# Latent attention: dividing the values by sums from a product with ones, and another order of the work

## What was changed

The exponents are no longer summed by ScalarE, and VectorE no longer scales the probabilities. Behind the product with the values TensorE does one of the same shape with ones in place of the values, into the other half of the same bank, so each sum stands once for each of 64 rows. VectorE inverts these 128 x 256 sums and multiplies the values by them on the way out of PSUM. The queries come in four fills of two head pairs instead of two of four; the folds of the output weights, scores and transposes are in another order on TensorE, two of these folds are evacuated by VectorE, and the `keep_busy` ahead of the transposes is gone. The diff, cut:

```diff
@@ latent_fills: which PSUM bank each fill takes, in order
-    v = [[((6, 0)[n % 2], ("latent", "v", n))] for n in range(ITEMS)]
-    order = s[0] + s[1] + [(6, ("fold", "out", 1))] + t[0] + s[2] + [(7, ("fold", "out", 2))]
-    order += v[0] + s[3] + t[1] + [(7, ("fold", "out", 3))] + v[1] + t[2] + t[3] + v[2] + v[3]
-    return order + [(7, ("latent", "y", 0))]
+    v = [[((6, 1)[n % 2], ("latent", "v", n))] for n in range(ITEMS)]
+    q = [[((6, 5)[n % 2], ("latent", "q", n))] for n in range(ITEMS)]
+    f = [[(7, ("fold", "out", n))] for n in range(ITEMS)]
+    order = q[0] + q[1] + s[0] + q[2] + s[1] + q[3] + f[0] + s[2] + t[0] + f[1] + s[3] + t[1] + f[2] + v[0]
+    order += t[2] + [(0, ("latent", "y", 0))] + v[1] + f[3] + t[3] + v[2] + v[3]
+    return order
...
@@ ScalarE
                         last = act.activation(PR[:, n, k * S:(k + 1) * S], PS[:, bank, i * S:(i + 1) * S], ACT.Exp,
-                                              bias=NM[:, n, k:k + 1], scale=RS[:, :],
-                                              accum_out=DEN[:, n, k:k + 1])
+                                              bias=NM[:, n, k:k + 1], scale=RS[:, :])
...
-                def values_out(n):
-                    evacuate(("latent", "v", n), (OT[:, n % 2, :], lambda ps: ps[:, 0:2 * P]))
-
+                def queries_out(n):
+                    evacuate(("latent", "q", n),
+                             (qT[:, 2 * n:2 * n + 2, :], lambda ps: ps[:, 0:2 * P].rearrange("p (i s) -> p i s", i=2)))
+
+                queries_out(0)
+                queries_out(1)
                 exponents(0)
+                queries_out(2)
+                queries_out(3)
+                output_weights_out(0)
+                exponents(1)
                 output_weights_out(1)
                 turned_out("latent", 0, 0)
-                exponents(1)
-                output_weights_out(2)
-                values_out(0)
                 exponents(2)
                 turned_out("latent", 1, 0)
-                output_weights_out(3)
                 exponents(3)
-                values_out(1)
                 turned_out("latent", 2, 0)
-                turned_out("latent", 2, 1)
                 turned_out("latent", 3, 0)
-                values_out(2)
-                values_out(3)
...
@@ VectorE
-            def scale(n):
-
-                link(inverse("latent", n))
-                rows = PR[:, n, :].rearrange("p (k s) -> p k s", k=HG)
-                dve.tensor_tensor(rows, rows, DEN[:, n, :].unsqueeze(2).to_broadcast([P, HG, S]), ALU.mult) \
-                    .then_inc(probs_ready, 1)
...
+            def output_weights_out(n):
+                bank = wait_filled(dve, "fold", "out", n)
+                dve.tensor_copy(PM[:, 2 * n:2 * n + 2, :], PS[:, bank, :].rearrange("p (i d) -> p i d", i=2)) \
+                    .then_inc(drained[bank], 1)
+
+            def latent_values_out(n):
+                bank = wait_filled(dve, "latent", "v", n)
+                link(dve.reciprocal(gated[:, 0:2 * P], PS[:, bank, 2 * P:4 * P]))
+                dve.tensor_tensor(OT[:, n % 2, :], PS[:, bank, 0:2 * P], gated[:, 0:2 * P], ALU.mult) \
+                    .then_inc(drained[bank], 1)
...
             maxima(0, halves=2)
             maxima(1)
-            scale(0)
+            maxima(2)
+            turned_out("latent", 0, 1)
             signs(2)
-            turned_out("latent", 0, 1)
-            maxima(2)
-            scale(1)
-            signs(3)
             maxima(3)
             turned_out("latent", 1, 1)
-            scale(2)
-            scale(3)
+            latent_values_out(0)
+            signs(3)
+            output_weights_out(2)
+            turned_out("latent", 2, 1)
+            latent_values_out(1)
+            output_weights_out(3)
+            latent_values_out(2)
             turned_out("latent", 3, 1)
+            latent_values_out(3)
             add_output("latent", TG[:, 1:2])
...
@@ TensorE
                 banks = [begin("latent", f"t{t}", n) for t in range(2)]
-                keep_busy(2, banks[0])
-                pe.wait_ge(probs_ready, n + 1)
+                wait_drained(pe, "latent", "s0", n)
+                wait_drained(pe, "latent", "s1", n)
...
-                for t in range(2):
-                    for e in range(2):
-                        at = n * 512 + e * 2 * P
-                        last = mm(PS[e * DC:(e + 1) * DC, bank, 0:2 * P], VV[:, t, :], PT[:, t, at:at + 2 * P],
-                                  start=t == 0, stop=t == 1, skip_group_check=True)
+                for sums in range(2):
+                    for t in range(2):
+                        for e in range(2):
+                            at = n * 512 + e * 2 * P
+                            last = mm(PS[e * DC:(e + 1) * DC, bank, sums * 2 * P:(sums + 1) * 2 * P],
+                                      ones[:, 0:DC] if sums else VV[:, t, :], PT[:, t, at:at + 2 * P],
+                                      start=t == 0, stop=t == 1, skip_group_check=True)
...
+            def latent_queries(n):
+
+                bank = begin("latent", "q", n)
+                for i in range(2):
+                    pair = 2 * n + i
...
             latent_queries(0)
             latent_queries(1)
-            wait_drained(pe, "latent", "q", 0)
             latent_scores(0)
+            latent_queries(2)
+            latent_scores(1)
+            latent_queries(3)
             fold_out(0)
-            latent_scores(1)
+            latent_scores(2)
+            latent_turned(0)
             fold_out(1)
-            latent_turned(0)
-            wait_drained(pe, "latent", "q", 1)
-            latent_scores(2)
+            latent_scores(3)
+            latent_turned(1)
             fold_out(2)
             latent_values(0)
-            latent_scores(3)
-            latent_turned(1)
-            fold_out(3)
-            for n in range(4):
-                wait_drained(pe, "fold", "out", n)
+            latent_turned(2)
             latent_output(0)
             latent_values(1)
-            latent_turned(2)
+            fold_out(3)
             latent_output(1)
             latent_turned(3)
             latent_values(2)
+            latent_output(2)
             latent_values(3)
-            latent_output(2)
             latent_output(3)
```

More of the change, by code:

```diff
@@ L86, in all_fills @@
     order += [(2, ("k3", 0)), (3, ("v3", 0)), (0, ("k3", 1)), (7, ("latent", "turn", 0))]
-    order += [(6, ("latent", "q", 0)), (5, ("latent", "q", 1)), (4, ("fold", "out", 0))]
     order += latent_fills()
@@ L260, in build @@
         row_max, diag_ready = sem("row_max"), sem("diag_ready")
-        probs_ready, rows_scaled, strip_done = sem("probs_ready"), sem("rows_scaled"), sem("strip_done")
+        rows_scaled, strip_done = sem("rows_scaled"), sem("strip_done")
         abs_ready, thr_ready, signs_ready = sem("abs_ready"), sem("thr_ready"), sem("signs_ready")
@@ L564, in _ @@
             turn_out("latent")
[L565 to L571, removed]
             latent_attention()
@@ L1190, in latent_scores @@
             def latent_scores(n):
+                wait_drained(pe, "latent", "q", n)
                 banks = [begin("latent", f"s{x}", n) for x in range(2)]
@@ L1204, in latent_values @@
                 bank = begin("latent", "v", n)
-                for t in range(2):
-                    for e in range(2):
-                        at = n * 512 + e * 2 * P
-                        last = mm(PS[e * DC:(e + 1) * DC, bank, 0:2 * P], VV[:, t, :], PT[:, t, at:at + 2 * P],
-                                  start=t == 0, stop=t == 1, skip_group_check=True)
+                for sums in range(2):
[5 more added lines that the diff above has]
+                                      start=t == 0, stop=t == 1, skip_group_check=True)
                 end(last, "latent", "v", n)
             def latent_output(n):
+                wait_drained(pe, "fold", "out", n)
                 wait_drained(pe, "latent", "v", n)
@@ L1236, in latent_queries @@
                                   start=c == 0, stop=c == 1)
-                end(last, "latent", "q", x)
+                end(last, "latent", "q", n)
             for n in range(4):
```

## What the kernel has to compute

```python
q_hk = (hidden_q @ Wq.T).reshape(b, s, H, K)
q_big = jnp.einsum('bshk,hkq->bshq', q_hk, w_kc_q)
...
kv_rope = kv_c * cos[None] + _rotate_half(kv_c) * sin[None]
q_r = jnp.einsum('bshq,hqr->bhsr', q_big, W_qr)
k_r = jnp.einsum('bld,hdr->bhlr', kv_rope, W_kr)
scores = jnp.einsum('bhsr,bhlr->bhsl', q_r, k_r)
attn = jax.nn.softmax(scores, axis=-1)
ctx_c = jnp.einsum('bhsl,bld->bhsd', attn, kv_rope)
ctx_lat = jnp.einsum('bhsd,hkd->bshk', ctx_c, w_kc_kv)
out = ctx_lat.reshape(b, s, H * K) @ Wo.T
```

## Where the time went without the edit

| what | us |
|---|---|
| median of three runs (174.16 to 174.98) | 174.84 |
| the profiled execution | 174.9 |
| its span, slowest core (cores 170.0 to 172.8) | 172.8 |
| TensorE busy | 160.3 (93%) |
| VectorE busy | 86.6 (50%) |
| ScalarE busy | 58.2 (34%) |
| GpSimd busy | 17.0 (10%) |
| latent queries on TensorE, from | 75.94 |
| latent scores, from | 79.70 |
| last latent output product, until | 104.8 |

### Profiler output for the unedited kernel

The page is one execution under the profiler, slowest core; times in us unless marked ns, Lnnn a source line. Parts: engine busy times, 40 slices in busy tenths (PEclk is TensorE's granted clock), DMA queues, the critical chain, the costliest instruction groups (busy, mean ns, idle before and its releaser), DMA issues.

```text
span 172.8 us, 3168 instructions; the slowest of 8 cores (170.0 to 172.8 us)
## 1 busy us (share of the span) xinstructions
PE 160.3 (93%) x1268; PEld 128.1 (74%) x1268; DVE 86.6 (50%) x237; ACT 58.2 (34%) x132; POOL 17.0 (10%) x45
## 2 busy tenths in 40 slices
PE   7899999899999999999697999898999997999983
PEld 5576888799999999887365679896576865466681
DVE  0799900351443235952899615724646650913651
ACT  2135233311011127243788732412054022052220
POOL 1283001500000000010000003003000202000010
PEclk9999999958999999999999999999999999999999
DMA  5899999999999998175000000000000000000000
GB/s 61 248 287 315 336 339 353 333 342 358 308 338 326 270 372 290 40 224 207 2 4 0 2 0 4 0 0 0 4 0 4 0 0 0 4 0 0 4 0 30
DMA packets 6813, 23.35 MB, mean 135 GB/s; under 512 B 1016, under 2 KB 2768, under 8 KB 6032
## 3 DMA queue, kind: packets, MB, share of 16 engines
q1 hardware_dynamic: 6800, 23.16, 41.8%
HBM read 23.03 MB, written 0.13 MB: 134 GB/s over the span
## 4 chain that ended last, share of the span: by engine, by line
PE 78%; DVE 8%; ACT 4%; DMA 3%; issue 3%; POOL 2%; SPq 1%; DVEq 0%; ACTq 0%; POOLq 0%
PE PS L1125 14%; PE PS L1138 6%; PE PS L1387 6%; PE PS L1065 6%; PE PS L1057 3%; PE PS L1285 3%; DMA less<-in_rope 3%; PE PS L1358 3%; PE PS L1013 2%; PE PS L1219 2%; PE PS L1235 2%; PE PS L1208 2%; PE PS L1186 2%; PE PS L1403 2%; PE PS L1412 2%
## 5 line engine op out<-in xcount | busy, mean ns | idle before, releaser
L1125 PEld LDWEIGHTS PS<-XT,WE 128*128 128x128 f32 x200 | 25.8, 209 | 0.3
L1125 PE MATMUL PS<-XT,WE 128*128 128x128 f32 x200 | 26.1, 293 | 0.0
L1065 PE MATMUL PS<-ones 128*128 128x128 f32 x130 | 22.6, 312 | 1.1 <-DVE absum L668 1.1
L1065 PEld LDWEIGHTS PS<-ones 128*128 128x128 f32 x130 | 19.2, 216 | 4.7 <-issue 3.5
L421 ACT ACTIVATE WE<-PS 128x512 f32<-128x512 f32 (+4 forms) x22 | 9.8, 449 | 25.6 <-PE PS L1369 11.2
L355 POOL TENSOR_TENSOR RS<-MV,eps 128x1 f32<-128x1 f32 x8 | 1.8, 228 | 127.7 <-DVE MV L634 127.7
L790 DVE TENSOR_REDUCE arena<-PS 128x4 f32<-128x1024 f32 x8 | 9.2, 1217 | 7.1 <-PE PS L1358 7.1
L752 DVE SCALAR_TENSOR_TENSOR gated<-early,PS 128x512 f32<-128x512 f32 (+2 forms) x7 | 4.4, 631 | 15.7 <-ACT early L487 11.8
L1138 PE MATMUL PS<-WE,early 128*128 128x256 f32 x50 | 12.0, 383 | 0.0
L487 ACT ACTIVATE early<-PS 128x512 f32<-128x512 f32 (+2 forms) x7 | 3.9, 553 | 21.7 <-PE PS L1125 21.7
L1387 PE MATMUL PS<-WE,arena 32*128 32x128 f32 x128 | 10.9, 296 | 0.0
(11 more groups left out here) (220 smaller groups left out, 254.7 us busy)
## 6 DMA issues: line engine op xcount, KB each, us to landing
WE<-in_experts SPq DMA_DIRECT2D x5, 1536.0 KB, 29.1
arena<-in_out SPq DMA_DIRECT2D x4, 640.0 KB, 20.6
arena<-in_mix SPq DMA_DIRECT2D x4, 576.0 KB, 10.1
arena<-in_wq SPq DMA_DIRECT2D x4, 512.0 KB, 13.1
arena<-in_w SPq DMA_DIRECT2D x1, 1408.0 KB, 26.7
WE<-in_experts SPq DMA_DIRECT2D x1, 1152.0 KB, 16.6
WE<-in_experts SPq DMA_DIRECT2D x1, 768.0 KB, 29.7
arena<-in_w3T SPq DMA_DIRECT2D x1, 640.0 KB, 28.4
```

What stands on the lines that cost most here:

```text
L1065: mm(PS[:, bank, 0:P], ones[:, :], ones[:, :], start=True, stop=True)
L1125: last = mm(PS[:, bank, f * P:(f + 1) * P], w[:, c, f * P:(f + 1) * P], XT[:, c, :], start=c == 0, stop=c == 1)
```

## Measured

New time over old: 1.0715, so slower.

| | before | after |
|---|---|---|
| median us (range, four runs each) | 174.5 (173.13 to 174.98) | 187.01 (185.63 to 187.29) |
| ratio, 95% interval | | 1.0715 (1.0632 to 1.0797) |
| profiled execution, us | 174.9 | 186.98 |
| its span, slowest core, us | 172.8 | 184.9 |
| spans of its eight cores, us | 170.0 to 172.8 | 179.4 to 184.9 |

The change costs 12.5 us, 7.2%. All of it lies in one stretch: on the slowest core it is 46.1 us from the first query product of the latent layer to the first product of the ternary layer, instead of 33.5.

The account below looks back on a forecast made before the run. TensorE was taken to bound the latent stage, busy 22.5 of 25.2 us. Terms of -5.5 + 4.1 + 8.2 = +6.8 us gave 181.6 us, range 178.0 to 185.0.

Parts of the forecast that it names:

- What TensorE gets rid of: Latent stage, TensorE: sixteen filler passes (2.8 us) and waits for scaled probabilities (1.7) and folded output weights (1.0) go, about 5.5 us.
- Products with ones: Latent stage, TensorE: a product with ones for every product with the values, as large as those, adds 4.1 us.
- The reciprocal: VectorE, between values and output product: inverting 256 columns takes about 1.75 us, by a slope of 6.3 ns per further column.
- New waits: TensorE between values and output: 2.3 us for each of four items, less a 1.0 us fold in item 1, 8.2 us.
- The clock: TensorE: three or four waits of over 2 us could halve the granted clock, adding 1 to 3 us, outside the sum.
- Later stages do the same work: Stages behind the latent stage: the same work as before, with no term in the sum.
- The way to the other side: VectorE's reciprocal costs only 0.4 us, like the multiplication; waits sum to 2.6 us, kernel about 174 us; chance of faster 0.10.

## Afterwards

### Why the prediction had the direction and the mechanism, but came out 5.4 us short

The measured time is 187.0 us, where 181.6 was predicted in a range of 178.0 to 185.0. The cause of the loss is the one that was named: VectorE inverts a 128x256 tile of sums between the values and the output product of each item, 1.76 us, and TensorE, whose products come in a fixed order, stands still meanwhile. With a copy in place of that reciprocal, and all else of the change kept, the kernel took 175.9 us. The loss has two parts: what the waits take (7.7 us), and what the clock loses because of them (4.5 us on the slowest core).

Step by step:

- **What TensorE gets rid of, 5.5 us (2.8 of filler products, whose result nobody reads, and waits of 1.7 and 1.0): right, 5.3.** The filler products counted 2.6 us. The transposes waited 0.1 us after the change, for the output weights not at all.
- **Products with ones, +4.1 us: a little less, 3.5.** 4.1 us is the busy time of the group, which overlaps with the product ahead of it. Without them, the waits kept, the kernel was 3.8 us faster (183.2 against 187.0), with a share of the clock in that.
- **The reciprocal, 1.75 us by a slope of 6.3 ns a column: right.** It took 1.758 us. The slope came from tiles of four and eight columns (179 and 204 ns) and held up to 256. The multiplication and copies run at another rate: 424 ns at 256 columns, 689 at 512, so 1.04 ns a column. The Trainium skill (Vector Engine (DVE) Microarchitecture Reference, section 5.2 "Measured stream behaviour on trn2") gives built-in operations of one or two sources 1.0417 ns a column; the multiplication and copies here agree, and the reciprocal, one source too, doesn't, so that the measurement decides. By that rule the kernel would have ended near the run with a copy, 175.9 us.
- **New waits, 8.2 us: near, 7.7.** Two items waited 2.4 us, a little over the 2.3 of the estimate. One had a fold in its wait, as forecast, and waited 1.6. The prediction said that nothing stood between values and output of the first item; it overlooked eight transposes there, and this wait was 1.3 us.
- **The clock: the step that failed.** It was named as a further 1 to 3 us and left out of the sum, and so of the predicted time. It took 4.5 us on the slowest core: the stretch from the queries to the ternary products fell from 46.1 to 41.6 us when products whose result nobody reads filled the waits and the clock stayed at 1.00, and the kernel from 187.0 to 181.3 us. On the slowest core 2.6 us of this lie in the layer itself (output products of 2.04 instead of 1.10 us twice, the last values product 2.58 instead of 1.90), the other 1.9 behind it, where the next layer's weights are centred at a clock of 0.50 (4.73 us instead of 2.81). On six of the eight cores of the same execution the stretch was 44.2 to 44.6 us, so the clock took 2.6 to 3.0 us there, as much as was named. The time is that of the slowest core, which was one of the two where it took 4.5; in three of four executions the slowest core had that same mean clock of 0.950, against 0.98 before. Why it took more on those two cores stays open. The Trainium skill (TensorE: Matmul & The Clock Gate, "What's actually happening") has the clock gated to half by how busy TensorE has been; the trace agrees: 0.59 us busy of 3.00, then 0.50.
- **Where the low clock could have been read.** The sum took the latent layer as running at full clock, which the slowest core of the kernel before shows. On six others of the same trace the clock was 0.50 for 3.4 us behind the layer's one wait of 1.7 us, and the stretch 35.1 to 35.3 us instead of 33.5. So 1.6 to 1.7 us of clock had gone behind one wait before the change made four.
- **Later stages do the same work: missed by 0.9 us, the bank.** The output sum moved to bank 0, which the next layer's first products fill, so that they wait for VectorE's read of it. With the sum in bank 3 the ternary products started 4.7 us after the last output product, as before the change, and 5.6 with it in bank 0.
- **Not seen: smaller pieces.** The queries in four fills took 4.2 us instead of 3.8, and each output product that follows a wait 1.10 us instead of 0.87.
- **The way to the other side had its sum wrong.** A reciprocal at the price of a multiplication was to leave 2.6 us of waits and a kernel of about 174 us. With 2.6 us in place of 8.2 the same terms give 174.8 - 5.5 + 4.1 + 2.6 = 176.0; with a copy there the waits were 2.4 us and the kernel took 175.9.

At full clock the sum is -5.3 + 3.5 + 7.7 + 0.9 + 0.4 + 0.5 = 7.7 us; another 0.4 us are in transposes that took 4.0 us instead of 3.7 and smaller differences. With filler in the waits the stretch was 8.1 us longer than before. With 4.5 us of clock it is 12.6, as the changed kernel's stretch was on the slowest core, and its time 12.5 us.

The order of the work is not at fault. With the old division (ScalarE sums the exponents, VectorE scales the probabilities) in the new order, the stretch was 33.4 us against 33.5 before. What the change meant to save, VectorE's pass over the probabilities, took 1.22 us for each item, mostly while TensorE had other products; what it put in place of it takes 2.2 us, in a spot where TensorE has little or nothing else.

### What to carry to other kernels

Take the per-column price of an operation from two sizes of that operation itself, before it is moved from a handful of columns to hundreds: two rows of 4 and 8 columns gave the reciprocal's 1.76 us within 1%. If a change makes TensorE wait several times in a row (here 1.3 to 2.4 us, four times), put the lost clock into the sum, for the core that it hits worst, and count the work behind the layer too. Look at the clock of all cores in the trace that you have, not of the slowest alone. And when a result moves to another PSUM bank, look at who fills that bank next.

### What the runs showed of the hardware

- A VectorE reciprocal costs 6.3 ns a column (204 ns at 8 columns, 1,758 at 256), six times the 1.04 of a multiplication or copy; a tile of 256 columns takes 1,758 ns against 424.
- Products that nobody reads, 0.7 to 1.5 us of them in each wait, kept the granted clock at 1.00 without making a wait longer, and took 4.5 us off the slowest core's 46.1.
- Behind the same wait of 1.7 us the granted clock was 0.50 for 3.4 us on six cores of the kernel before, and stayed at 1.00 on two.
- Four exponents of 128x256 on ScalarE, which wrote their sums before and do not after, are only 0.3 us quicker for it: 1.94 us for four after, and 2.20 us before (82.39 to 84.60), although each sum had an instruction of 0.21 us of its own.
